# Projection in tiles of 128, 128 and 32 rows, values projected straight into token order, and the fold moved to tiles 25 to 31

### What is the reference?

```python
# C = 32, D = 288, E = 144, HEADS = 8, DH = 18, SF = 4, n_tok = 4096; scale = DH ** -0.5
for wr, br, wqkv, we, be in blocks:
    cols = unfold(t)                                   # (4, 288, 4096): 3x3 patches
    xr = einsum('bdn,ed->ben', layernorm_cols(cols, ln_g, ln_b), wr) + br
    q, k, v = split(xr.transpose(0, 2, 1) @ wqkv.T, 3) # 144 columns each
    # 8 heads of 18, tokens in 4 spans of 1024
    attn = softmax(einsum('bhsnd,bhsmd->bhsnm', q, k) * scale)
    o = einsum('bhsnm,bhsmd->bhsnd', attn, v)
    t = fold(einsum('ben,fe->bfn', o, we) + be + cols) # back to (4, 32, 64, 64)
```

### What was edited?

The combined weight keeps its natural order (144 rows of queries, 144 of keys, 144 of values). Queries and keys come in two tiles of 128 rows and a rest of 32 rows; the rest is laid out as four blocks of 32 partitions with 128 tokens each (`qkv_rest`), and has its own small spread of the inverse standard deviation (`rstd4`). The values are projected with the image as the stationary operand, so they come out in token order (`v_tokens`), and ScalarE scales them when it copies them; their transposes and the rows `vrow` are gone. The constant part of the values is moved into the bias of the output projection, which is worked out at setup (`bv`, `bes`, `be_all`). The fold's four parts go from tiles 1, 3, 5, 7 to 25, 27, 29, 31 of the same head; GpSimd's product in `normalise` is cut into six pieces and goes to the end of the head in front. The TensorE loops over heads are given a fixed slot (`head_slot`), and the store of the third part becomes four stores of 32 rows.

```diff
-MT = 3 * E // 4
+WIDE = (BANK, BANK, P)
+QK = 2 * E
+WQ = 3 * E + 2 * FR
-    def loop(eng, lo, hi):
+    def loop(eng, lo, hi, slot=None):
-        return nc.Fori(lo, hi, 1, engines=bass.OrderedEngineSet([eng.engine]), hint_back_edge=True)
+        return nc.Fori(lo, hi, 1, engines=bass.OrderedEngineSet([eng.engine]), hint_back_edge=True,
+                       head_slot={} if slot is None else {eng.engine: slot})
...
# SyncE, setup of each block: two more loads and stores
+                sp.dma_start(wes[:, :], we[L]).then_inc(wload, 16)
+                sp.dma_start(be_all[L], bes[0:1, :]).then_inc(wprep_st, 16)
# SyncE, store_part
+                if t < 2:
+                    sp.dma_start(rows.rearrange("a r n -> r a n"), parts[:, t, :, :]).then_inc(part_stored[t], 16)
+                else:
+                    for j in range(4):
+                        sp.dma_start(rows[:, :, j * P:(j + 1) * P].rearrange("a r n -> r a n"),
+                                     parts[32 * j:32 * j + 32, t, :, 0:P]).then_inc(part_stored[t], 16)
...
# TensorE, setup of each block
+                pe.wait_ge(wprep_out, 6 * L + 5)
+                for a in range(2):
+                    last = mm(misc[0:32, P:P + 9 * C], bv[:, a:a + 1].to_broadcast([FR, 32]),
+                              wes[:, a * 9 * C:(a + 1) * 9 * C], start=(a == 0), stop=(a == 1))
# TensorE, projection
+            def spread_rstd4(g):
+                pe.wait_ge(rstd4_done, START + g)
+                for j in range(4):
+                    last = mm(aux[0][32 * j:32 * j + 32, P:2 * P], guess[:, 1, j:j + 1].to_broadcast([P, 32]),
+                              ident[:, :], start=True, stop=True)
+                last.then_inc(rb4_ready, 1)
             def qkv(g, par, t, i, folded, loads, spread_in_aux=True):
...
-                    if t >= 2:
-                        pe.wait_ge(qn_ready, START + 4 * g + t - 1)
-                last = mm(aux[t % 2][0:MT, :], wc[:, i * 3 * E + t * MT:i * 3 * E + (t + 1) * MT],
+                last = mm(aux[t][:, :], wc[:, i * 3 * E + t * P:i * 3 * E + (t + 1) * P],
                           T3c[:, par, i:i + ROWS, :].rearrange("p y x -> p (y x)"), start=(i == 0), stop=(i == 2))
-            def turn_v(g, a2):
-                pe.wait_ge(act_split, START + 5 * g + 5)
-                pe.wait_ge(qn_ready, START + 4 * g + 3 + a2)
-                for a in range(2 * a2, 2 * a2 + 2):
-                    o = (a % 2) * E
-                    pe.transpose(aux[a2][:, o + VA:o + E], vrow[:, 1, a * P:(a + 1) * P], ident[0:MT, 0:MT])
-                    last = pe.transpose(aux[a2][:, o:o + VA], vrow[0:VA, 0, a * P:(a + 1) * P],
-                                        ident[0:VA, 0:VA])
-                last.then_inc(vt_ready, 1)
+            def qkv_rest(g, par):
+                pe.wait_ge(qn_ready, START + 3 * g + 1)
+                for i in range(3):
+                    for j in range(4):
+                        last = mm(aux[0][32 * j:32 * j + 32, 0:P], wc[:, i * 3 * E + 2 * P:i * 3 * E + QK],
+                                  T3c[:, par, i + 2 * j:i + 2 * j + 2, :].rearrange("p y x -> p (y x)"),
+                                  start=(i == 0), stop=(i == 2))
+                last.then_inc(qkv_ready, 1)
+            def v_tokens(g, par, j):
+                if j % 2 == 0:
+                    pe.wait_ge(qn_ready, START + 3 * g + (3 if j == 0 else 2))
+                o = (j % 2) * E
+                for i in range(3):
+                    last = mm(aux[j // 2][:, o:o + E],
+                              T3c[:, par, i + 2 * j:i + 2 * j + 2, :].rearrange("p y x -> p (y x)"),
+                              wc[:, i * 3 * E + QK:(i + 1) * 3 * E], start=(i == 0), stop=(i == 2))
+                if j % 2:
+                    last.then_inc(vt_ready, 1)
# TensorE, step
-                fold_slots = (1, 3, 5, 7)
-                qkv_slots = (9, 10, 11, 14, 15, 16, 17, 18, 20, 21, 22, 24)
+                fold_slots = (25, 27, 29, 31)
+                qkv_slots = (9, 10, 11, 14, 15, 16)
+                v_slots = (21, 22, 24, 25)
...
-                            if q in (27, 28):
-                                turn_v(g, q - 27)
-            steps(pe, step)
+                            if q == 18:
+                                qkv_rest(g, par)
+                                spread_rstd4(g)
+                            if q in v_slots:
+                                j = v_slots.index(q)
+                                if j == 2:
+                                    pe.wait_ge(ct_ready, START + 2 * n + 3)
+                                v_tokens(g, par, j)
+            steps(pe, step, slot=186)
# ScalarE, take_v (value_rows is gone)
-                act.activation(Vall[:, bass.ds((g % VRING) * 4 + 2 * a2, 2), :].rearrange("p k e -> p (k e)"),
-                               aux[a2][:, 0:2 * E], ACT.Copy).then_inc(vt_used, 1)
+                for j in range(2 * a2, 2 * a2 + 2):
+                    last = act.activation(Vall[:, bass.ds((g % VRING) * 4 + j, 1), :].rearrange("p k e -> p (k e)"),
+                                          aux[a2][:, (j % 2) * E:(j % 2 + 1) * E], ACT.Copy, scale=guess[:, 1, j:j + 1])
+                last.then_inc(vt_used, 1)
# VectorE, step
-                            if pre and half and q in (13, 17, 21, 25):
-                                scale(g, (q - 13) // 4)
-                            if pre and half and q in (15, 19, 23):
-                                residue(g, (q - 15) // 4)
-                            if post and par == 0 and half and q == 8:
+                            if pre and half and q in (13, 17, 20):
+                                scale(g, (13, 17, 20).index(q))
+                            if pre and half and q in (15, 19, 22):
+                                residue(g, (15, 19, 22).index(q))
+                            if post and par == 0 and half and q == 31:
                                 add_fold(p)
# GpSimd, normalise, and its place in step
-                pool.tensor_tensor(OPc[0:NR, :, :, :].rearrange("c a y x -> c (a y x)"),
-                                   OPc[0:NR, :, :, :].rearrange("c a y x -> c (a y x)"),
-                                   Rb[:, :, :, :].rearrange("c a y x -> c (a y x)"), ALU.mult).then_inc(norm_done, 1)
+                for a in range(2):
+                    for y in range(0, 2 * ROWS + 2, 6):
+                        last = pool.tensor_tensor(OPc[0:NR, a, y:y + 6, :], OPc[0:NR, a, y:y + 6, :],
+                                                  Rb[:, a, y:y + 6, :], ALU.mult)
+                last.then_inc(norm_done, 1)
...
                 values(n, 2)
-                if post and par == 1:
-                    normalise(p + 1)
...
                     sums(g + 1, 1 - par, r + LEAD // 2 + par)
+                if post and par == 1:
+                    normalise(p + 1)
```

More of the change, by code:

```diff
@@ L148, in preact_block @@
         wc = sb("wc", [TQ, 9 * E])
-        cq = sb("cq", [MT, 4])
+        cq = sb("cq", [P, 3])
+        one_row = sb("one_row_s", [FR, 2])
+        bv = sb("bv", [FR, 2])
+        bes = sb("bes", [32, 9 * C])
         wes = sb("wes", [FR, 2 * 9 * 32])
@@ L168, in preact_block @@
         rstd = sb("rstd", [P, BANK])
[L169 to L172, removed]
+        rstd4 = sb("rstd4", [P, P])
+        qn = sb("qn", [P, 3, BANK])
+        resid = sb("resid", [P, 3, BANK])
+        parts = sb("parts", [P, 3, 3, BANK], BF16)
         Vall = sb("Vall", [P, VRING * 4, E])
@@ L282, in preact_block @@
         LATE = (UN - LEAD) // 2
+        part_incs = (16, 16, 64)
         def qy(m):
@@ L309, in low_parts, with steps @@
             eng.nop(nofuse=True)
-            eng.tensor_copy(parts[:, t, 1, :], resid[:, t, :]).then_inc(m_done, 1)
+            n = WIDE[t]
+            eng.tensor_copy(parts[:, t, 1, 0:n], resid[:, t, 0:n]).then_inc(m_done, 1)
             eng.wait_ge(m_done, START + 3 * g + t + 1)
-            eng.tensor_tensor(parts[:, t, 2, :], resid[:, t, :], parts[:, t, 1, :], ALU.subtract).then_inc(l_done, 1)
-        def steps(eng, step, between=lambda: None):
+            eng.tensor_tensor(parts[:, t, 2, 0:n], resid[:, t, 0:n], parts[:, t, 1, 0:n],
+                              ALU.subtract).then_inc(l_done, 1)
+        def steps(eng, step, between=lambda: None, slot=None):
             step(0, 0, 0, True, False, first=True)
@@ L322, in steps @@
             between()
-            with loop(eng, LEAD // 2, (UN - LEAD) // 2) as r:
+            with loop(eng, LEAD // 2, (UN - LEAD) // 2, slot) as r:
                 step(2 * r, r, 0, True, True)
@@ L405, in load_image @@
             def load_image(g, par):
-                sp.wait_ge(qkv_ready, START + 4 * (g - 1))
+                sp.wait_ge(qkv_ready, START + 3 * (g - 1))
+                sp.nop(nofuse=True)
+                sp.wait_ge(vt_ready, START + 2 * (g - 1))
+                sp.nop(nofuse=True)
                 sp.wait_ge(sum_step, START + 5 * (g - 1))
```

(139 more changed lines are left out.)

90 lines of the change are left out of this document (47 added, 43 removed).

### What did one profiled run look like?

How to read it: one execution, slowest core, us unless ns; L and a number is a source line. 1 busy time by engine, 2 the same in 40 slices (tenths; PEclk the granted TensorE clock), 3 DMA queues, 4 the chain that set the end, 5 groups by cost and what they waited for, 6 DMA issues and landing times.

```text
span 7728.3 us, 186127 instructions
## 1 busy us (share of the span) xinstructions
PE 7431.8 (96%) x52148; PEld 3114.7 (40%) x52148; DVE 4991.8 (65%) x9805; ACT 3979.4 (51%) x7375; POOL 1528.7 (20%) x1510
## 2 busy tenths in 40 slices
PE   3899989999999999999999999999999999899999
PEld 1434434444444444444444444444444433343333
DVE  3577757777777777777777777777777677322222
ACT  0256646666666666665666666666666566400000
POOL 0212112222222222222222222222222200110000
PEclk9889989999999999999999999999999999999999
DMA  3212222232222223222222222222322222321100
GB/s 71 61 56 63 61 54 80 71 81 68 80 70 75 76 64 79 70 80 69 80 70 80 70 77 72 71 78 65 80 69 80 68 67 64 67 46 18 32 18 4
DMA packets 494544, 503.17 MB, mean 65 GB/s; under 512 B 249504, under 2 KB 376080, under 8 KB 493412
## 3 DMA queue, kind: packets, MB, share of 16 engines
q1 hardware_dynamic: 493780, 492.97, 23.9%
HBM read 352.15 MB, written 138.27 MB: 63 GB/s over the span
## 4 chain that ended last, share of the span: by engine, by line
PE 93%; DVE 2%; ACT 1%; issue 1%; DMA 1%; SPq 1%; ACTq 0%; POOL 0%; DVEq 0%; POOLq 0%
PE wsum L826 20%; PE two L807 19%; PE score L815 19%; PE aux L749 13%; PE score L973 9%; PE aux L776 5%; PE aux L724 2%; PE two L959 1%; PE two L982 1%; PE aux L734 1%; PE aux L761 1%; PE aux L760 1%; ACT Pt L1051 1%; PE wsum L966 1%; DVE mxs L1265 1%
## 5 line engine op out<-in xcount | busy, mean ns | idle before, releaser
L1265 DVE TENSOR_REDUCE mxs<-two 128x1 f32<-128x512 f32 x6144 | 4051.8, 685 | 1694.4 <-PE two L807 1676.5
L1051 ACT ACTIVATE Pt<-score 128x512 f32<-128x512 f32 x6144 | 3483.5, 598 | 2359.9 <-PE score L815 2331.0
L815 PE MATMUL score<-Q,K 111*128 111x512 bf16 x6144 | 2352.4, 383 | 54.0 <-ACT Pt L1051 29.5
L807 PE MATMUL two<-K,Q 108*128 108x512 bf16 x6144 | 2360.1, 385 | 32.4 <-DVE mxs L1265 16.8
L826 PE MATMUL wsum<-Pt,Vh 128*32 128x256 f32 x24576 | 1650.5, 386 | 1.9 <-ACT Pt L1051 1.8
L749 PE MATMUL aux<-T3c,wc 96*108 96x512 f32 x2304 | 1199.1, 608 | 20.4 <-DVE qn L1253 14.8
L807 PEld LDWEIGHTS two<-K,Q 108*128 108x128 bf16 x6144 | 618.5, 101 | 1279.3 <-DVE mxs L1265 597.0
L815 PEld LDWEIGHTS score<-Q,K 111*128 111x128 bf16 x6144 | 598.4, 98 | 1173.7 <-ACT Pt L1051 960.7
L826 PEld LDWEIGHTS wsum<-Pt,Vh 128*32 128x32 f32 x24576 | 642.7, 109 | 805.8 <-issue 434.5
L1448 POOL COPY Vh<-Vall 128x144 f32 (+1 forms) x384 | 117.9, 307 | 3220.9 <-PE wsum L826 3219.4
L973 PE MATMUL score<-Vall,w2s 96*128 (+1 forms) x1536 | 676.8, 597 | 0.0
(11 more groups left out here) (133 smaller groups left out, 3565.6 us busy)
## 6 DMA issues: line engine op xcount, KB each, us to landing
qkp<-parts SPq DMA_DIRECT2D x192, 324.0 KB
wc<-wc_all SPq DMA_DIRECT2D x87, 486.0 KB
Q<-qkp SPq DMA_DIRECT2D x384, 108.0 KB
K<-qkp SPq DMA_DIRECT2D x384, 108.0 KB
OPc<-o_pad SPq DMA_DIRECT2D x48, 742.5 KB
Rb<-rden_pad SPq DMA_DIRECT2D x192, 185.6 KB
o_pad<-On SPq DMA_DIRECT2D x1536, 20.6 KB
Q<-qkp SPq DMA_DIRECT2D x384, 72.0 KB
```

The costliest lines, as they stand in the source:

```text
L807: mm(p1_bank(k, par, alone), Q6[0:PROD, par, tile], K6[0:PROD, par, s * SPAN + i * BANK:s * SPAN + (i + 1) * BANK], start=True, stop=True) ...
L815: mm(score[i][:, :], K6[:, par, tile], Q6[:, par, s * SPAN + i * BANK:s * SPAN + (i + 1) * BANK], start=True, stop=True).then_inc(p2_ready, 1)
L1051: act.activation(Pt[:, kt % 4, i * BANK:(i + 1) * BANK], score[i][:, :], ACT.Exp, scale=SCALE).then_inc(exp_done, 1)
L1265: dve.tensor_reduce(mxs[:, s // 2, i, (s % 2) * 8 + q:(s % 2) * 8 + q + 1], p1_bank(2 * (8 * s + q) + i, par, alone), AX_X, ALU.max).then_ ...
```

### What were the times without the change?

| | |
|---|---|
| time, median of 3 runs | 7722.94 us (7715.83 to 7727.11) |
| profiled execution, its own time | 7730.2 us |
| its span | 7728.3 us |
| mean granted TensorE clock | 0.986 of full speed |
| ScalarE busy | 3979.4 us, 51% of the span |
| GpSimd busy | 1528.7 us, 20% |
| 2000 to 4000 us: TensorE busy | 1984.31 of 2000 us |
| 2000 to 4000 us: VectorE busy | 1469.43 of 2000 us |
| 0 to 400 us (setup of weights and first norm): TensorE busy | 231.56 of 400 us |

### Faster or slower?

The kernel now needs 1.2% less time.

The changed kernel takes 7630.94 us (median of 4 runs, 7611.26 to 7640.66) beside 7719.49 us before (four runs, the three of the table of the kernel before and one more): ratio 0.9884, 95% interval 0.9871 to 0.9897. That is 88.5 us less; 165 us less were forecast.

The account below looks back on a forecast made before the run. TensorE, busy 96% of the span, was taken as the bound. About 1.9 us saved per chunk, 180 us in all, less some 15 us of setup, gave 7723 - 165 = 7558 us; predicted 7555 us, 7470 to 7650 us in 8 cases of 10.

Parts of the forecast that it names:

- The sign and the source of the gain: TensorE's queue per chunk: old projection 11.8 us, new 9.7 to 10.5 us, about 180 us saved in all; chance of faster 0.88.
- The fold's new place: Fold moved to tiles from which the value transposes have gone; claimed to cost nothing.
- its own rival, a slower kernel: TensorE waits 2.5 us in tiles 18 to 25 of each of 86 heads, ending at 7770 us; slower had chance 0.08.
- VectorE and ScalarE get less work: Load of VectorE and ScalarE: claimed to fall, with no size given.
- For the fixed slot no row has a price.: Fixed slot of TensorE's loops over heads: no profile row gave it a price, so no time was counted.
- The setup's 15 us: Longer setup, with three blocks and one more product, copy and store after each other: gives back some 15 us.

### Why was the prediction half right?

**The sign and the source of the gain were right.** TensorE set the pace. The old projection, 12 wide products of 0.86 us and two blocks of transposes, was counted as 11.8 us per chunk, and the new one as 9.7 to 10.5 us. In the chain of waits the new one takes 9.4 us: six wide products 5.2 us, the rest of 32 rows 0.79 us, the small spread 0.22 us, the values in token order 3.25 us (counted: 5.2, 0.75 to 1.5, 0.25 and 3.5 us). The main cause of the measured gain is this. With all of the change but the fold and GpSimd's product back in their old places, the kernel took 7539.8 us beside 7716.8 us before: 177 us less, which is 1.84 us for each of 96 chunks with the longer setup already in it. The forecast had 165 us. A pass of the main loop, two heads and so two chunks, fell from 132.2 to 127.9 us, 2.2 us per chunk; that is a little less than the 2.4 us that the chain's rows give.

**The step that failed:** "The fold's new place lies in tiles from which the transposes have gone and should cost nothing." It costs about 90 us (7630.9 us with it, 7539.8 us without), because two things meet. First, 27 instructions fewer ahead of VectorE's main loop and 12 fewer in it moved its code, and now the branch that closes the loop takes 2.5 us (median) instead of 0.26 us in each pass. Secondly, the fold used to give TensorE 9 us of work in the tiles right behind that branch, work that needs nothing from VectorE. With the fold there VectorE catches up unnoticed: the kernel before, given the same pause by 217 added instructions, still took 7713.4 us beside 7715.6 us. With the fold in tiles 25 to 31 nothing covers it: TensorE waits for VectorE 48.7 us between 1000 and 6000 us, where it was 2.4 us, and falls of the clock from 2.4 to 1.2 GHz come on top, 113 us at the lower level in that stretch; it was 48 us before and is 44 us with the fold put back. When the pause was removed by 39 added instructions and nothing else, the kernel took 7516.5 us, TensorE's waits for VectorE were 6.9 us and the time at the lower level 20.5 us. What the clock cost is an estimate: what TensorE did in the 69 us between 113 and 44 us could at best have been done in half the time, so up to some 35 us of the 90. That the falls follow from the idle stretches is read from one trace of each kernel; no run held the clock fixed.

**The time lies in the stated range although this step failed.** The range of 7470 to 7650 us was wide enough for a loss of 90 us that nothing in the prediction stood for; its own rival, a slower kernel, had another cause. As a forecast of this kernel's time, that part was luck.

**"VectorE and ScalarE get less work" was true and no help.** VectorE's busy time fell from 4992 to 4820 us, but an average says nothing of a pause of 2.6 us at one spot of each pass.

**"For the fixed slot no row has a price."** In the changed kernel it is worth nothing: 7624.3 us without it, 7630.9 us with it, with ranges that overlap. That is only because VectorE's pause hides TensorE's; with VectorE's pause gone, taking the slot out cost 100 us (7616.6 after 7516.5 us), and TensorE's branch took 2.58 us instead of 0.41 us.

**The setup's 15 us were about right, though little of it can be seen later.** The weights of all three blocks are set up before the first chunk. TensorE's first wide product of the projection started at 195.7 us in the changed kernel after 175.4 us, 20 us later, and 16 to 18 us later in two other kernels with the new projection. The chunks projected before the loop then make up for most of it: the first product for the maxima's constants started at 412.2 us after 404.6 us.

**The way to slower that was named did not come.** It was a wait of TensorE in tiles 18 to 25 of each head, where the spread, the scaling and the value products follow each other: 2.5 us in each of 86 heads and 7770 us. Between 1000 and 6000 us the changed kernel's trace has no wait of TensorE ahead of the rest of 32 rows or of the value products. The waits came at a place where the diff changes nothing but the position of the code and what stands behind it.

### What carries over to other kernels?

Adding or taking instructions ahead of a long loop, or in it, can make its closing branch take 2.5 us instead of 0.3 or 0.4 us; it did so here for VectorE, an engine off the critical path, and for TensorE. Look at the time from each engine's branch to its next pass, in the old and in the new trace, before anything else is explained, and at whether a transfer of instructions starts between the two. Work that needs no other engine and stands right behind a loop's branch is a cushion for such pauses: before it is moved away, see which pause it covers. And a part that measures as worth nothing can be worth 100 us as soon as another pause that hides it is gone, so each part is best tried again after the first repair.

### What did the runs show of the hardware?

- The pause goes with the place of the code. With the head and the closing branch of VectorE's main loop at places 47 and 195 (modulo 256, in the built program) or 35 and 195, the branch took 2.5 us; at 74 and 234 or 86 and 234 it took 0.26 us. The branch stands 404 or 416 instructions behind the head, and neither length decided it. Only these places of the main loop were tried, so where the limit lies stays open.
- In all kernels with VectorE's pause (among them the kernel before with 217 instructions added) a transfer of queue 14, which carries instructions, starts 0.7 us behind the branch (median). In those without it the first one starts 6.8 to 8.2 us behind the branch (medians). The former carried 452 to 470 packets on this queue, the latter 266 to 283.
- TensorE's instructions go through queue 8, with 523 packets where its branch pauses (2.6 us) and 525 in the same kernels where it doesn't; what differs is when a transfer starts: with the branch where there is a pause (0.0 us in the median), 1.1 us behind it (median) where there is none.
- The Trainium skill says (Runtime: NRT & Kernel Launch, section Instruction fetch mechanics) that a taken branch whose target lies outside the current window of two pages of instructions forces a DMA fetch of the target's page before execution can go on. The transfers inside the pauses agree with that. Which places need the fetch is not shown: with the pause and without it, VectorE's head stands in one stretch of 256 instructions of the built program and its branch in the next (1071 and 1475 with it, 1098 and 1514 without).
- TensorE runs the 24 matmul instructions of the values, 144 columns each and with a new 96x128 weight each, in 3.25 us of the chain, 0.135 us apiece; the forecast had 0.148 us from instructions of 128 columns scaled by columns.
